# Layer 1's factors in short rows, POOL's additions per sample and new orders in a four-layer graph kernel

## The chip, the cores and the metric

One Trainium2 chip, all 8 of its cores. Every core runs the same program on its own eighth of the batch and exchanges nothing with the others. The metric is the device time in microseconds (us) of the slowest core; 105.14 us is the median of three runs of the kernel before.

## The reference

64 samples, each with 128 nodes of 256 features, an adjacency `adj` of 128 x 128 and a mask, go through four graph layers. Each layer is preceded by a normalisation and followed by the residual addition:

```python
h = jnp.maximum(_layernorm(x, axis=-1), 0.0);  x = x + L0(h, adj, nodemask)
...                                             # the same with L1, L2, L3
def L0(X):   # Wqk -> q, k;  v = X @ Wv
    w = mask * einsum('bid,bid->bi', q, adj @ (k * mask)) / sqrt(256)
    return softmax(w, axis=1)[:, :, None] * v
def L1(x):   # query, key, value, each with a bias
    weight = adj * exp(query @ key.T)
    return (weight / weight.sum(2)) @ value
def L2(x):   # s = (x @ w) @ a;  A = leaky(8 tanh((s_i + s_j) / 8));  exp(A) * adj, normalised, @ x @ w
...
def L3(x):   # H = (adj != 0): h = relu(conv(x, W1, b1)); layer norm with gamma, beta; y = conv(h, W2, b2)
    return y + x
```

## The kernel before

A core holds eight samples as four pairs (`.0` to `.3` in the orders, g in the code; `_a` and `_b` are the samples of a pair). Nodes lie on the 128 partitions. Nothing is looped: `ORDER` lists, for each of five engines, the steps in the order in which that engine's queue gets them, and every step waits on semaphores for its inputs. An engine never skips ahead, so a step that waits holds everything behind it. SP's list is the order in which the loads are issued.

Products that must be accurate are made of three matmuls: factor and activation are each split into a high and a low part (`_hi`, `_lo`; ACT makes the high one, DVE or POOL the low one), and low x high, high x low and high x high are summed.

Layer 0 works with m0 = Wq Wk' (step `m0`, tile `raw_0`), so that the score of a node is h m0 times the gathered neighbours g0. `turn0` transposes h through TensorE, `hi0`/`lo0` split it, `masked` scales the adjacency with mask and `rstd` (tile `adm`, on POOL), `gather0` multiplies it with h, `gathered0` copies g0 out. `project0_a` and `project0_b` multiply a sample with m0 and Wv at once, in rows of 512 columns (tiles `mv_hi`, `mv_lo`). `w0` on DVE makes the scores, then `turn_w`, `wrow`, `exp0`, `prow`, `turn_soft` and `soft` make the softmax, and `x1` adds the layer's result.

Layer 1 uses m1 = Wk' [Wq bq] (step `m1`, tile `raw_1`, 257 columns with the bias as the last); `vecs` makes the bias vectors out of the same tile. `hi_m1`, `lo_m1` and `out_vecs` copy both out of PSUM. Layer 1 goes on with `mix1`, `values1`, `scores1` (it reads hT, which POOL's `full1` adds up from its two parts) and `average1`; `x2` adds `xb`, which POOL's `xv` made of the residual and a bias. In layer 3 POOL's `xb` and `xbh` do the like for the end.

At the end `second` multiplies the hidden layer, `turn_sq` transposes its summed squares, `var_h` on DVE makes the variance, POOL the `rstd_h`, DVE's `z` the normalised product, `scatter` the last product and `out` the sum that is stored.

```python
m1_bank = [flat(3 - c, B, D + 1) for c in range(C)]
raw = [sb(f"raw_{g}", [P, 1024 + (C if g == 1 else 0)]) for g in range(NG)]
...
WARM_UPS = 9
```

## Time and profile before

| | |
|---|---|
| median of 3 runs (lowest to highest) | 105.14 us (104.71 to 105.85) |
| the profiled execution | 105.0 us, span of its slowest core 103.2 us, all cores 102.0 to 103.2 us |
| busy: PE, DVE, ACT, POOL | 95.9, 82.1, 72.0, 68.7 us |
| TensorE's granted clock, core 4 | 1.000 |
| read from HBM | 5.39 MB |

The span runs from the first to the last instruction of a core; the profiled execution's own time is 1.8 us longer than the longest span. PE is TensorE, DVE is VectorE, ACT is ScalarE, POOL is GpSimd, SPq is the queue that issues the transfers. Busy time of PE is modelled for pipelined matmuls, and an fp32 matmul appears as two passes.

### The profile page before, as it was taken

How to read it: one execution, taken by the hardware profiler on the slowest of the kernel's cores; microseconds unless marked ns; L12 is line 12 of the kernel's file. 1: busy time of each engine (PE TensorE's matmuls, PEld its weight loads, DVE VectorE, ACT ScalarE, POOL GpSimd, SP SyncE). 2: the span in 40 equal slices, each digit the busy share in tenths (PEclk: the TensorE clock that was granted, in tenths of full speed). 3: DMA queues.
4: the chain of work that ended last, by engine and by line, in shares of the span. 5: the costliest groups of instructions: out<-in, count | busy, mean ns of one | idle time of the engine just before them, and what ended most of it. 6: DMA issues, size and time to landing. Idle time of an engine off the chain costs nothing.

```text
span 103.2 us, 2270 instructions; the slowest of 8 cores (102.0 to 103.2 us)
## 1 busy us (share of the span) xinstructions
PE 95.9 (93%) x656; PEld 87.0 (84%) x656; DVE 82.1 (80%) x393; ACT 72.0 (70%) x181; POOL 68.7 (67%) x91
## 2 busy tenths in 40 slices
PE   6986699999999999999999998999999999999960
PEld 6965488778788999999999986997999999999920
DVE  0052597899989989999999899988978957789990
ACT  4025285677549875799995999999989999991000
POOL 4011676587979999799948744550689596779810
PEclk9999999999999999999999999999999999999999
DMA  3999999610000000000000000000000000002025
GB/s 56 260 212 277 338 385 321 192 56 2 0 0 3 0 3 6 3 0 0 0 0 6 0 0 0 0 0 10 0 0 3 0 0 0 6 0 102 0 105 203
DMA packets 3728, 6.58 MB, mean 64 GB/s; under 512 B 514, under 2 KB 2050, under 8 KB 3716
## 3 DMA queue, kind: packets, MB, share of 16 engines
q1 hardware_dynamic: 3716, 6.44, 20.3%
q8 instruction: 5, 0.08, 0.4%
q14 instruction: 7, 0.06, 0.3%
HBM read 5.39 MB, written 1.05 MB: 62 GB/s over the span
## 4 chain that ended last, share of the span: by engine, by line
PE 79%; DMA 8%; DVE 4%; SPq 2%; issue 2%; ACT 1%; POOL 1%; DVEq 0%; ACTq 0%; POOLq 0%
PE psum L872 71%; PE psum L868 8%; DMA cols<-in_cols_dram 8%; DVE XA L676 1%; ACT H L445 1%; DVE H L671 1%; DVE hidden_lo L650 1%; POOL adm L382 1%; PE psum L1006 1%; SPq L265 0%; SPq L271 0%; SPq L263 0%; SPq L261 0%; SPq L269 0%; DVEq L94 0%
## 5 line engine op out<-in xcount | busy, mean ns | idle before, releaser
L323 POOL TENSOR_TENSOR rstd<-var,minus_half 128x2 f32<-128x2 f32 x16 | 11.5, 717 | 13.8 <-DVE var L623 13.7
L642 DVE TENSOR_TENSOR hT_lo<-psum,hT_hi 128x512 fp32r<-128x512 f32 x16 | 10.9, 679 | 1.3 <-ACT hT_hi L594 0.7
L445 ACT ACTIVATE H<-XA,nmr 128x256 f32<-128x256 f32 x16 | 7.3, 506 | 5.5 <-DVE nmr L629 5.3
L455 ACT ACTIVATE hT_hi<-psum 128x512 fp32r<-128x512 f32 x12 | 7.1, 593 | 4.4 <-PE psum L868 4.4
L872 PE MATMUL psum<-pw_lo,hidden_hi 128*128 128x258 f32 x32 | 9.7, 302 | 0.2 <-DVE hidden_lo L650 0.2
L872 PE MATMUL psum<-hT_lo,pw_hi 128*128 128x256 f32 x32 | 9.5, 296 | 0.0
L872 PE MATMUL psum<-pw_hi,hidden_lo 128*128 128x258 f32 x32 | 9.0, 283 | 0.0
L872 PE MATMUL psum<-pw_hi,hidden_hi 128*128 128x258 f32 x32 | 9.0, 282 | 0.0
L872 PE MATMUL psum<-hT_hi,pw_lo 128*128 128x256 f32 x32 | 9.0, 280 | 0.0
L872 PE MATMUL psum<-hT_hi,pw_hi 128*128 128x256 f32 x32 | 8.9, 279 | 0.0
L416 POOL TENSOR_TENSOR xb<-XB,rows 128x512 f32<-128x512 f32 x4 | 5.4, 1342 | 5.3 <-DVE XB L843 5.3
L872 PE MATMUL psum<-vy,eb 128*128 128x257 f32 x32 | 8.3, 380 | 0.0
L868 PE MATMUL psum<-ident,H 128*128 128x128 f32 x48 | 7.1, 275 | 1.1 <-ACT H L445 1.1
L868 PEld LDWEIGHTS psum<-ident,H 128*128 128x128 f32 x48 | 5.5, 141 | 2.3 <-issue 1.1
L474 ACT ACTIVATE raw<-psum,cols 128x256 f32<-128x256 f32 x16 | 6.7, 475 | 0.7 <-PE psum L872 0.3
L872 PE MATMUL psum<-mv_lo,hT_hi 128*128 128x512 f32 x16 | 6.9, 433 | 0.0
L485 ACT ACTIVATE hidden_hi<-psum,cols 128x256 fp32r<-128x256 f32 x16 | 6.8, 487 | 0.0
L650 DVE TENSOR_TENSOR hidden_lo<-raw,hidden_hi 128x512 fp32r<-128x512 f32 x8 | 5.7, 732 | 1.2 <-ACT raw L474 0.8
L397 POOL TENSOR_TENSOR squares<-squares 128x512 f32<-128x512 f32 x4 | 5.2, 1291 | 2.1 <-ACT squares L493 2.1
L420 POOL TENSOR_TENSOR xb<-xb,XA 128x512 f32<-128x512 f32 x4 | 5.1, 1280 | 2.2 <-ACT XA L450 2.2
L872 PEld LDWEIGHTS psum<-pw_lo,hidden_hi 128*128 128x128 f32 x32 | 6.0, 189 | 0.5 <-issue 0.4
L872 PE MATMUL psum<-mv_hi,hT_hi 128*128 128x512 f32 x16 | 6.3, 393 | 0.0
(170 smaller groups left out, 361.0 us busy)
## 6 DMA issues: line engine op xcount, KB each, us to landing
raw<-in_w_dram SPq DMA_DIRECT2D x2, 512.0 KB, 10.4
XA<-in_x_dram SPq DMA_DIRECT2D x3, 256.0 KB, 8.2
out_dram<-XA SPq DMA_DIRECT2D x3, 256.0 KB, 2.2
raw<-in_wqk_dram SPq DMA_DIRECT2D x1, 513.0 KB, 7.0
raw<-in_wqk_dram SPq DMA_DIRECT2D x1, 512.0 KB, 4.3
adjT<-in_adjT_dram SPq DMA_DIRECT2D x4, 128.0 KB, 8.2
wv<-in_wv_dram SPq DMA_DIRECT2D x2, 256.0 KB, 8.5
adj<-in_adj_dram SPq DMA_DIRECT2D x1, 512.0 KB, 11.8
```

What stands on the lines that cost most here:

```text
L323: gp.tensor_tensor(rstd[g][:, :], var[g][:, :], minus_half[:, :], ALU.pow).then_inc(s_ln[g], 1)
L397: gp.tensor_tensor(sq[:, 0:2, :, :], sq[:, 0:2, :, :], sq[:, 2:4, :, :], ALU.add).then_inc(s_sqsum, 1)
L416: gp.tensor_tensor(xb[g][:, :, :], XB[g][:, :, :], wide(b2_bc), ALU.add).then_inc(s_xb, 1)
L420: gp.tensor_tensor(xb[g][:, :, :], xb[g][:, :, :], XA[g][:, :, :], ALU.add).then_inc(s_xbh, 1)
L445: last = sc.activation(H[g][:, b, :], X[l][g][:, b, :], ACT.Relu, bias=nmr[g][:, b:b + 1])
L455: sc.activation(hT_hi[g][:, :, :, :], quarters(g, A), ACT.Copy).then_inc(s_hi[l], 1)
L474: last = sc.activation(hidden[g][:, k, :, :], src[:, i, :, :], ACT.Relu, bias=b1_col[:, k:k + 1])
L485: last = sc.activation(hidden_hi[g % 2][:, k, :, :], src[:, i, :, :], ACT.Relu, bias=b1_col[:, k:k + 1])
L642: v.tensor_tensor(hT_lo[g][:, :, :, :].rearrange("p c b n -> p (c b n)"), flat(g, A), hT_hi[g][:, :, :, :].bitcast(F32).rearrange("p c b n ...
L650: v.tensor_tensor(hidden_lo[g % 2][:, half, :, :], hidden[g][:, half, :, :], hidden_hi[g % 2][:, half, :, :].bitcast(F32), ALU.subtract).t ...
L868: return nc.tensor.transpose(dst, src, ident[:, :])
L872: last = mm(dst, a, b, start=(i == 0), stop=(i == len(terms) - 1))
```

## The change

Six edits, and new orders for all five engines.

- Layer 1's load writes four rows of 1024 bytes for each partition in place of one of 4104 bytes. The two bias columns no longer come with it: POOL copies them from `cols` in the step `bqk`, which now stands ahead of everything else in POOL's list, and `m1` waits for that copy too.
- Layer 0's factor is loaded in two halves, and `m0` is two steps, one for each half.
- Pair 0's `project0` becomes `query0` (columns of m0) and `value0` (columns of Wv), 256 columns each. `query0` no longer waits for Wv's parts; `x1` waits for `value0`.
- POOL's `full1`, `xv`, `xb` and `xbh` work on one sample at a time, and who reads them waits for one sample.
- `var_h` is divided: `mean_sq`, which needs the turned squares only, and the rest. The factor -1/512^2 moves into a column of `w32_p`, so that one DVE instruction for each sample is gone. For pair 3 the turned squares go to PSUM tile 0.
- `m0` and `m1` use other PSUM banks, so `turn0.2` waits until `m1` is copied out.

```diff
 "sync":
-  wqk0 x_a x_b wqk1 adjT.0 cols wv0 x.1 mask_rows x.2 adjT.1 x.3 w2 rows adjT.2 wv1 adjT.3 w31 w32 adj
+  x_a wqk0_a x_b cols wqk0_b adjT.0 mask_rows wqk1 x.1 x.2 adjT.1 wv0 x.3 adjT.2 adjT.3 wv1 rows w31 w32 w2 adj
...
-        m1_bank = [flat(3 - c, B, D + 1) for c in range(C)]
+        m1_bank = [flat(2, (A, B)[c], D + 1) for c in range(C)]
...
-                    sp.dma_start(raw[1][:, :], wqk1_in).then_inc(s_wqk1, 16)
+                    sp.dma_start(wqk1[:, :, 0:D], wqk1_in).then_inc(s_wqk1, 16)
...
                     pool.wait_ge(s_cols, 16)
+                    gp.tensor_copy(wqb1[:, :, D], bq_col).then_inc(s_bq, 1)
                     gp.tensor_tensor(bqk[:, :], bq_col, bk_col, ALU.mult).then_inc(s_bqk, 1)
...
-                gp.tensor_tensor(hT[g][:, :, :, :], hT_hi[g][:, :, :, :].bitcast(F32),
-                                 hT_lo[g][:, :, :, :].bitcast(F32), ALU.add).then_inc(s_full, 1)
+                gp.tensor_tensor(hT[g][:, :, b, :], hT_hi[g][:, :, b, :].bitcast(F32),
+                                 hT_lo[g][:, :, b, :].bitcast(F32), ALU.add).then_inc(s_full, 1)
...
+            def hidden_mean_square(b, g):
+                if g < NG - 1:
+                    dve.wait_ge(s_z_mm[b], g + 1)
+                dve.wait_ge(s_sq_mm, g + 1)
+                v.tensor_scalar(hT[g][:, 0, b, :], turned_squares(g, b), 1.0 / DH, 0.0, ALU.mult, ALU.add,
+                                accum_out=mean_square[g][:, b:b + 1]).then_inc(s_lnh[g][b], 1)
...
-                v.tensor_scalar(minus_scaled, own(g, b, D, 1), -1.0 / (DH * DH), None, ALU.mult)
...
+                    if g == 2:
+                        pe.wait_ge(s_lo_of["m1"], 1)
+                        pe.wait_ge(s_vecs, 1)
...
+                    if step == f"query0_{'ab'[b]}":
+                        ready("m0")
+                        pe.wait_ge(s_lo[0], 1)
+                        pe.wait_ge(s_g0, 1)
+                        project(own(0, b, 0, D), 0, b, m0_p).then_inc(s_tv0_mm[b], 1)
+                    if step == f"value0_{'ab'[b]}":
+                        ready("wv0")
+                        pe.wait_ge(s_w0[b], 1)
+                        if b == 1:
+                            pe.wait_ge(s_wrow, 1)
+                        project(own(0, b, D, D), 0, b, wv0_p).then_inc(s_v0_mm, 1)
...
                     pe.wait_ge(s_wqk1, 16)
+                    pe.wait_ge(s_bq, 1)
```

What stands on PE after the warm-ups in the kernel before; `raw_1` with 257 columns is `m1`, `H_0,adm_0` is `gather0.0`, the three rows behind it are `vecs` and the beginning of `project0_a.0`:

```order
L872 MATMUL psum_3<-raw_0 128x256 x4
L868 MATMUL psum_0<-ident,H_0 128x128 x4
L872 MATMUL psum_3<-raw_1 128x257 x2
L872 MATMUL psum_2<-raw_1 128x257 x2
L872 MATMUL psum_0<-H_0,adm_0 128x256 x2
L872 MATMUL psum_2<-cols,raw_1 128x1 x4
L872 MATMUL psum_2<-bqk,ones 128x1
L872 MATMUL psum_0<-mv0_lo,hT_hi_0 128x512
```

The same place on PE in the kernel after:

```order
L951 MATMUL psum_3<-raw_0 128x256 x4
L885 MATMUL psum_0<-ident,H_0 128x128 x4
L889 MATMUL psum_0<-H_0,adm_0 128x256 x2
L889 MATMUL psum_2<-raw_1 128x257 x4
L889 MATMUL psum_2<-cols,raw_1 128x1 x4
L889 MATMUL psum_2<-bqk,ones 128x1
L889 MATMUL psum_0<-mv0_lo,hT_hi_0 128x256
```

`gather0.0` moved ahead of `m1`, and the first products with m0 have 256 columns; the value products of pair 0 stand further back, behind `turn0.2` and `turn_w.0`.

ACT in the kernel before, from the copy of m1 on (`H_3` is `norm0.3`, `tT_2` is `gathered0.2`, `pwv1_hi` and `pw2_hi` are `hi_wv1` and `hi_w2`):

```order
L502 ACTIVATE m1_hi<-psum_2 128x256
L455 ACTIVATE hT_hi_1<-psum_1 128x512
L450 ACTIVATE tT_1<-psum_1,rstd_1 128x256 x2
L445 ACTIVATE H_2<-XA_2,nmr_2 128x256 x2
L445 ACTIVATE H_3<-XA_3,nmr_3 128x256 x2
L536 ACTIVATE erow_0,esum_0<-wrow_0,nmax_0 2x128
L455 ACTIVATE hT_hi_2<-psum_2 128x512
L429 ACTIVATE pwv1_hi<-wv1 128x516
L429 ACTIVATE pw2_hi<-w2 128x516
L450 ACTIVATE tT_2<-psum_2,rstd_2 128x256 x2
```

ACT in the kernel after, the same place (`mv0_hi<-wv0` is `hi_wv0`, `pw31_hi` is `hi_w31`):

```order
L514 ACTIVATE m1_hi<-psum_2 128x256 x2
L441 ACTIVATE mv0_hi<-wv0 128x2x256
L457 ACTIVATE H_2<-XA_2,nmr_2 128x256 x2
L467 ACTIVATE hT_hi_1<-psum_1 128x512
L462 ACTIVATE tT_1<-psum_1,rstd_1 128x256 x2
L548 ACTIVATE erow_0,esum_0<-wrow_0,nmax_0 2x128
L467 ACTIVATE hT_hi_2<-psum_2 128x512
L441 ACTIVATE pwv1_hi<-wv1 128x516
L441 ACTIVATE pw31_hi<-raw_2 128x1024
L457 ACTIVATE H_3<-XA_3,nmr_3 128x256 x2
L462 ACTIVATE tT_2<-psum_2,rstd_2 128x256 x2
```

`hi_w31`, which waits for a load of 512 KB, moved ahead of `norm0.3`; `hi_wv0` moved ahead of `norm0.2`.

DVE at the end of the kernel before, from the last variance on (`mv_3` to `var_3` are `var_h_b.3`, `XA` are the `out` steps):

```order
L658 TENSOR_SCALAR mv_3<-psum_3 128x1
L659 TENSOR_SCALAR hT_3,mean_square_3<-psum_3 128x128
L662 SCALAR_TENSOR_TENSOR var_3<-psum_3,mv_3,mean_square_3 128x1
L665 TENSOR_SCALAR var_3<-var_3 128x1
L676 TENSOR_TENSOR XA_1<-psum_1,xb_1 128x256 x2
L671 SCALAR_TENSOR_TENSOR H_3<-psum_3,rstd_h_3,bw2 128x256 x2
L676 TENSOR_TENSOR XA_2<-psum_2,xb_2 128x256 x2
L676 TENSOR_TENSOR XA_3<-psum_3,xb_3 128x256 x2
```

The same end on DVE in the kernel after:

```order
L676 SCALAR_TENSOR_TENSOR var_3<-psum_3,mean_square_3 128x1
L679 TENSOR_SCALAR var_3<-var_3 128x1
L690 TENSOR_TENSOR XA_2<-psum_2,xb_2 128x256
L685 SCALAR_TENSOR_TENSOR H_3<-psum_3,rstd_h_3,bw2 128x256 x2
L690 TENSOR_TENSOR XA_2<-psum_2,xb_2 128x256
L690 TENSOR_TENSOR XA_3<-psum_3,xb_3 128x256 x2
```

Two instructions of the last variance and pair 1's two outputs are no longer here; on PE pair 1's `scatter` moved ahead of the last `second` accordingly.

## Rows read from the trace of the kernel before

**Rows 1.** Page, part 4: the chain that ended last, shares by engine.

```profile
PE 79%; DMA 8%; DVE 4%; SPq 2%; issue 2%; ACT 1%; POOL 1%; DVEq 0%; ACTq 0%; POOLq 0%
```

**Rows 2.** Stages of core 4: start:end, length, busy us per engine (instructions), clock, DMA.

```profile
14.20:25.00 10.80, 10.76 (x57) 8.55 (x56) 9.76 (x59) 7.64 (x21) 7.75 (x15) 1.00 0.58 182
...
35.00:45.00 10.00, 10.00 (x78) 9.59 (x77) 9.22 (x50) 7.35 (x20) 9.40 (x12) 1.00 0.01 3
...
60.00:65.00 5.00, 4.50 (x33) 3.97 (x33) 4.81 (x24) 4.80 (x15) 1.89 (x2) 1.00 0.00 0
```

**Rows 3.** Chain of waits in order of time: start us, length us, what.

```profile
0.74 0.39 SPq L269
...
2.12 0.43 SPq L271
...
3.06 7.92 DMA cols<-in_cols_dram
...
14.26 1.64 PE psum L872 x6
...
74.99 4.59 PE psum L872 x36
```

**Rows 4.** Timeline of the first stage: start, length, engine, line, operation [idle before].

```profile
7.32 0.71 POOL L323 TENSOR_TENSOR rstd<-var,minus_half 128x2 f32<-128x2 f32 x1 [5.46 <-DVE var L623]
...
9.16 2.00 PE L872 MATMUL psum<-raw 128*128 128x257 f32 x8 [0.41 <-DMA raw<-in_wqk_dram]
...
11.38 0.61 POOL L382 TENSOR_TENSOR adm<-adjT,mr 128x256 f32<-128x256 f32 x1
...
11.95 0.19 POOL L346 TENSOR_TENSOR bqk<-cols 128x2 f32<-128x2 f32 x1
...
13.07 0.95 PE L872 MATMUL psum<-cols,raw 128*128 128x1 f32 x8
...
15.63 0.72 DVE L686 TENSOR_TENSOR m_lo<-psum,m_hi 128x256 fp32r<-128x256 f32 x2
```

**Rows 5.** Page and issues of single transfers: KB, then us from issue to landing.

```profile
GB/s 56 260 212 277 338 385 321 192 56 2 0 0 3 0 3 6 3 0 0 0 0 6 0 0 0 0 0 10 0 0 3 0 0 0 6 0 102 0 105 203
...
raw<-in_wqk_dram SPq DMA_DIRECT2D x1, 512.0 KB, 4.3
...
raw<-in_wqk_dram SPq DMA_DIRECT2D x1, 513.0 KB, 7.0
...
raw<-in_w_dram SPq DMA_DIRECT2D x1, 512.0 KB, 9.4
```

**Rows 6.** Timeline of POOL, and the scores on PE.

```profile
31.76 1.29 POOL L327 TENSOR_TENSOR hT<-hT_hi,hT_lo 128x512 f32<-128x512 f32 x1
...
34.85 1.06 PE L872 MATMUL psum<-hT,tT 128*128 128x128 f32 x8
...
39.86 1.28 POOL L413 TENSOR_TENSOR xb<-XB,rows 128x512 f32<-128x512 f32 x1
...
93.91 0.74 POOL L399 TENSOR_TENSOR squares<-squares 128x256 f32<-128x256 f32 x1
```

**Rows 7.** Timeline of the end on PE and DVE.

```profile
96.72 1.89 PE L872 MATMUL psum<-H,G 128*128 128x256 f32 x8
...
96.92 0.16 DVE L658 TENSOR_SCALAR mv<-psum 128x1 f32<-128x1 f32 x1
...
97.32 0.22 DVE L662 SCALAR_TENSOR_TENSOR var<-psum,mv,mean_square 128x1 f32<-128x1 f32 x1
...
99.09 1.40 DVE L676 TENSOR_TENSOR XA<-psum,xb 128x256 f32<-128x256 f32 x4
```

**Rows 8.** Timeline: the issue of layer 3's factor, and two steps of ACT.

```profile
10.65 0.56 SPq L287 DMA_DIRECT2D raw<-in_w_dram  x1
...
19.13 0.91 ACT L445 ACTIVATE H<-XA,nmr 128x256 f32<-128x256 f32 x2 [0.26 <-DVE nmr L629]
...
31.19 1.04 ACT L429 ACTIVATE pw_hi<-raw 128x1024 fp32r<-128x1024 f32 x1
```

187 lines of the change are left out of this document (101 added, 86 removed).

## The prediction

> **What bounds the kernel now.** I read the chain of waits first: by its shares, PE holds 79% of the span and the transfers 8% [rows 1]. Then the stages, to see where PE's time is PE's own: from 14.2 us on its busy time equals the length of the stage (10.76 of 10.80, 10.00 of 10.00), with 0.5 us idle in the stage at 60 us, and the granted clock is 1.00, the higher of its two levels [rows 2]. In the same stages DVE (9.76 of 10.80) and at 35 us POOL (9.40 of 10.00) have little left, so they follow PE closely but do not hold it. Third, the beginning of the chain: before PE's unbroken work at 14.26 stands the transfer of `cols`, which lands at 3.06 + 7.92 = 10.98 us [rows 3], and behind it POOL's `adm`, the gather and `vecs` [rows 4]. So the kernel is a start of 14.26 us that the loads set, 82 us of PE, and an end on DVE. PE's products are the same ones after the change. The time can therefore move by the start, by the end, and by pauses that new orders close or open.
>
> **The start.** In the kernel before, m1 needs 2.00 us from the landing of its factor, the gather 1.1 us from the end of `adm` (11.38 + 0.61) to the start of `vecs`, and `vecs` 1.2 us from 13.07 to 14.26 [rows 3, 4]. After the change the gather stands before m1, so the products with m0 begin 3.2 us (2.00 + 1.2) after the later of two events.
>
> The first is the landing of layer 1's factor. Before, it is fourth in SP's list and lands at 2.12 + 7.0 = 9.1 us with 1,281 KB issued up to it; layer 0's factor, 512 KB, lands at 0.74 + 4.3 = 5.0 us [rows 3, 5]. Now it is eighth: counting the sizes in the new list, 1,424 KB. At the old pace, 769 KB in 4.1 us, the 912 KB beyond the first 512 take 4.9 us: 9.9 us. At the pace of the slices around 12 us, 338 to 385 GB/s, where the rows of the loads are 1 to 3 KB, they take 2.6 us: 7.6 us. The slice in which the 4,104-byte rows move has 212 GB/s [rows 5]. I take 8.9: shorter rows help, but the bytes still move in the early stretch.
>
> The Trainium skill, page "DMA: Bandwidth & Descriptors", section "Why small descriptors are slow (HBM only)", states a fixed overhead of about three cycles for each packet, so four short rows should cost more than one long one: by that rule an estimate is 512 x 35 against 128 x 132 cycles, 6% more, so the factor would land 0.3 us after the 9.9 of the old pace, and the sum below would be 104.1 us. The trace leans the other way, with 212 GB/s for the long rows against 338 to 385 GB/s later, but other things differ between these slices too.
>
> The second event is the end of `gather0.0`. `cols` moves from sixth to fourth place, with 524 KB up to it. It cannot land before 5.0 us; before, it landed 1.9 us after the factor issued two places ahead, so 5.0 to 6.9. POOL now does `bqk` first, which holds `rstd0.0` behind it: three small instructions (0.19 busy each), 0.8 with the gaps as I estimate from the 0.4 us between the landing at 10.98 and `adm` at 11.38, which hold one of them; then rstd 0.71; then the scale and `adm`, 0.9; then 1.1 for the gather. That is 3.5 us after `cols`, 8.5 to 10.4 us; I take 9.4. So the products begin at 9.4 + 3.2 = 12.6 us instead of 14.26: **-1.7 us**. At best both events come at 8.5 and it is -2.6; if the factor lands as late as `cols` did with as many bytes ahead (11.0), it is 0.
>
> **What could eat the head start.** `query0` needs only m0. Wv now has 2,320 KB issued up to it, 1,677 before, and is wanted only for `value0`, behind `turn0.2`; with the pace above it lands about 12.5, before PE has even begun `turn0.1`, so 0. `turn0.2` now waits for `lo_m1` and the vectors, and `turn_w.0` and `value0` are queued behind it on PE; DVE's `lo_m1` is 0.72 us [rows 4] and comes after one score and the vectors. Bounds 0 and 0.7; I take **+0.2**, nearer the lower one, since PE has a turn and a gather to do meanwhile. `x1` waits for both `value0` and holds the statistics on DVE; the softmax ends later than `value0_b`, so 0. Pair 0's products are 24 of 256 columns in place of 12 of 512. Six of 512 take 1.64 us and 36 of 256 to 258 take 4.59 [rows 3]: 24 x 0.128 = 3.1 against 12 x 0.27 = 3.3, so 0, with -0.2 and +0.2 as ends. On ACT `hi_w31` moves ahead of `norm0.3`: 1.04 us of ACT [rows 8], covered as long as its load is there, see the second rival.
>
> **POOL.** Sixteen more instructions of 256 columns. A pair of them costs between 2 x 0.61 (the `adm` row) and 2 x 0.74, against 1.28 for one of 512 [rows 4, 6]: -0.06 to +0.20 us for each of 16, eight of which fall into the stretch where POOL is 94% busy. At the upper end that is 1.6 us against 0.6 us idle in 10. The sums are early, though: `full1.0` ends at 33.05 and its scores start at 34.85, 1.8 us of cover [rows 6], and the head start moves both. On the path I take **0**, with +1.0 as the upper bound and -0.3 as the lower, where a sample's sum that comes earlier shortens a pause.
>
> **The end.** After the last `second` DVE works from 96.92 to 100.49 [rows 7]. The multiplication and the mean square (96.92 to 97.32) fall out of this: -0.4. Two of six outputs move ahead: 2 x 0.35, -0.7. Against that PE does two scatters before the last `second`: 4 of the 8 passes that take 1.89 us, at most +0.9, less if they fill pauses. From -1.1 to +0.5, I take **-0.3**. The wait of `turn_sq.3` for pair 0's outputs holds the last `second` behind it, but those outputs lie two pairs back.
>
> **Sum.** 105.0 - 1.7 + 0.2 - 0.3 = 103.2 us against the profiled execution; that one is 0.1 below the median of 105.14, so **103.3 us**. Its own band is 102.4 to 104.0. A change of 1% (1.05 us) is about what a measurement of this kernel can tell from none.
>
> **Rivals.**
> 1. *The head start never comes.* The factor lands at 9.9 to 11.0 us because the eighth place costs more than short rows give, or `cols` with its 96-byte rows still trails the others. Then the start saves 0 to 1.2 us: 103.8 to 105.0, likeliest 104.6. For it: the 1.9 us by which `cols` trails now, and 143 KB more ahead of the factor. Against it: 212 GB/s is the lowest of the full slices. Chance 0.20. The Trainium skill's rule on packets makes this case.
> 2. *Slower: `hi_w31` waits in front of `norm0.3`.* Layer 3's factor lands at 10.65 + 9.4 = 20.05 us now; 3,984 KB are issued up to it in the new list, 4,241 in the old. Behind it ACT has 1.04 + 0.91 us [rows 5, 8] until h of pair 3 is there. PE wants it at about 12.6 + 3.1 + 3.3 for the products of pairs 0 and 1 + 2.8 for turns, gathers and short waits (an estimate), 21.8. From a landing at 19.9 us on it costs; at 21.6 the head start is gone; at 22.8 the time is 106.2. For it: nothing else of ACT can pass. Against it: fewer bytes ahead than now. Chance 0.07.
> 3. *POOL becomes the bound.* If each pair of additions costs 0.2 more and the long products with beta and gamma do not shift, `rstd` and the sums come up to 1 us late between 25 and 55 us, and PE waits: 104.3. DVE, at 9.22 to 9.76 of 10, would have the same effect if it cannot follow. For it: the stage rows. Against: their own inputs come earlier too. Chance 0.15.
> 4. *More than forecast.* Both events at 8.5 us and the 0.5 us idle at 60 us closed: 105.1 - 2.6 - 0.5 - 0.3 = 101.7. Chance 0.12.
>
> **How the numbers follow.** The forecast has 0.46. Faster by over 1% (below 104.09): 0.46 + 0.12, 0.05 of the first rival and 0.03 of the third, 0.66. Slower by over 1% (above 106.19): the second rival's 0.07 and 0.02 each of the first and third, 0.11. Within 1%: the rest, 0.23. The range goes from the fourth rival's 101.7 to above the third with the upper ends of the unknown costs, the start saving nothing, +0.7 for `turn0.2` and nothing else: 105.1 + 0.7 = 105.8. I give 101.6 to 105.8.
>
> **What would show it.** In the trace after, the first product of m0's low part with h begins near 12.6 us; m1 between 9.0 and 9.8, after `gather0.0`; layer 1's factor lands near 8.9; ACT has no wait of over 0.5 us for the load of layer 3's factor; POOL's additions of 256 columns take 0.6 to 0.74 us; PE is idle for less than 1 us from there to the last `second`; and that ends about 3.1 us before the last output. A first product after 13.8 us, PE idle for over 2 us in between, or a clock that falls to its lower level in the gaps before m1, would make the prediction wrong.

## The result, and the profile after

The changed kernel is **slower**: 106.64 us (median of four runs, 106.61 to 106.81) against 105.02 us of the kernel before beside it, a ratio of 1.0178 with a 95% interval of 1.0146 to 1.021. The forecast was 103.3 us with a range of 101.6 to 105.8, and 0.11 on slower by over 1%. The profiled execution took 106.8 us with a span of 105.0 us. In some executions a core runs its beginning at the lower clock and ends some 2 us late; an execution over 1.5% above the fastest of its kernel, or with one half of the chip over 1% slower than the other, is left out of all ratios and, in the experiments, of the times given, so this effect stays in where it is common (e3, e4, e8, e15, e16).

Three numbers for each core hold the whole account, and all experiments below are read by them: when the **first product** with m0's low part begins, the **middle** from there to the start of the last product of `second`, and the **end** from there to the end of the span. On the slowest core before: 14.26 + 82.34 + 6.60 = 103.2 us. On the slowest core after: 13.86 + 85.23 + 5.91 = 105.0 us. So the start gave 0.4 us where 1.7 was forecast, the end gave 0.7, and the middle, in which PE's work is the same but for pair 0's queries by halves and two scatters, took 2.9 us more. A first product behind 13.8 us and PE idle for over 2 us behind it (2.19 here) are two of the prediction's own signs of being wrong.

The loads first, of the kernel after: the page's bytes per slice of 2.6 us, then the issue of layer 1's factor (KB, and us from issue to landing), and in the chain what followed it.

```profile
GB/s 52 192 219 291 300 357 184 307 131 29 0 0 3 0 3 6 3 0 0 0 6 0 0 0 0 0 3 0 6 0 3 0 0 0 6 100 0 100 11 192
```

```profile
raw<-in_wqk_dram SPq DMA_DIRECT2D x1, 512.0 KB, 7.0
```

```profile
3.98 6.96 DMA raw<-in_wqk_dram
10.98 4.53 PE psum L889 x30
...
23.33 1.06 issue
24.39 0.63 PE psum L885 x4
```

The first two slices move less than before [rows 5], 52 and 192 against 56 and 260 GB/s, and the factor lands at 3.98 + 6.96 = 10.94 us. Before, it landed at 9.1 on the slowest core, from which the prediction was worked out; on all eight cores it landed at 8.9 to 10.1 (median 9.5) before, and at 9.2 to 11.3 (median 10.9) after. The timeline of the start (start, length, engine, line, operation, idle before and what ended it) shows that the rest came close to what was worked out:

```profile
7.70 0.61 POOL L393 TENSOR_TENSOR adm<-adjT,mr 128x256 f32<-128x256 f32 x1
...
8.62 1.03 PE L889 MATMUL psum<-H,adm 128*128 128x256 f32 x4
...
10.98 2.00 PE L889 MATMUL psum<-raw 128*128 128x257 f32 x8 [1.33 <-DMA raw<-in_wqk_dram]
...
12.82 0.95 PE L889 MATMUL psum<-cols,raw 128*128 128x1 f32 x8
...
13.86 0.36 PE L889 MATMUL psum<-mv_lo,hT_hi 128*128 128x256 f32 x1
```

`adm` ends at 8.31 instead of 11.99 [rows 4] and the gather at 9.65, but PE then waits 1.33 us for the factor, and m1, the vectors and the first product follow it as closely as before.

The largest single loss of the middle lies in one place. Timeline of SP and ACT, to be held against rows 8:

```profile
10.26 0.43 SPq L300 DMA_DIRECT2D raw<-in_w_dram  x1
...
22.44 1.06 ACT L441 ACTIVATE pw_hi<-raw 128x1024 fp32r<-128x1024 f32 x1 [3.04 <-DMA raw<-in_w_dram]
...
23.40 0.89 ACT L457 ACTIVATE H<-XA,nmr 128x256 f32<-128x256 f32 x2
...
24.39 0.63 PE L885 MATMUL psum<-ident,H 128*128 128x128 f32 x4 [1.06 <-issue]
```

Layer 3's factor is issued as early as before (10.26 against 10.65) and lands at 22.4 us. The 20.05 us that the prediction took for it is the landing on one core of the kernel before, and an early one: on all eight it landed at 19.6 to 22.4 us before (median 21.2) and at 20.1 to 22.5 after (median 21.8). Before, nothing waited for it at that time, so neither its lateness nor its spread cost anything. Now `hi_w31` stands in front of `norm0.3` and waits 3.04 us for it, `norm0.3` begins at 23.40 instead of 19.13, and `turn0.3` on PE, which needs that h, comes after a pause of 1.06 us. The stages (start:end, length, busy us of PE, PEld, DVE, ACT, POOL, clock, DMA) show PE's idle time, which over the whole middle is 2.19 us here and was 0.76 before:

```profile
20.00:25.00 5.00, 3.94 (x23) 3.17 (x22) 3.73 (x24) 2.56 (x6) 3.95 (x7) 1.00 0.42 145
...
35.00:45.00 10.00, 10.00 (x80) 9.51 (x78) 9.04 (x50) 7.88 (x22) 9.82 (x12) 1.00 0.01 3
...
60.00:65.00 5.00, 4.68 (x35) 4.25 (x34) 4.39 (x24) 5.00 (x15) 2.68 (x4) 1.00 0.00 0
70.00:75.00 5.00, 4.42 (x35) 4.04 (x34) 4.76 (x16) 4.57 (x14) 3.55 (x4) 1.00 0.02 5
```

The same wait reaches PE on other cores in part by a second way. On core 7 the pause ahead of `turn0.3` is only 0.17 us, and PE pauses again at 30.7 us, for DVE:

```profile
25.38 1.90 POOL L365 TENSOR_TENSOR raw<-raw,cols 128x1024 f32<-128x1024 f32 x1
25.64 1.93 DVE L714 CUSTOM_DVE_ANT_0 w2a<-w,rows 128x256 f32<-128x256 f32 x1
...
27.36 1.35 POOL L368 TENSOR_TENSOR raw<-raw 128x512 f32<-128x512 f32 x1
27.49 1.50 DVE L714 CUSTOM_DVE_ANT_0 w2a<-w,rows 128x256 f32<-128x256 f32 x1
...
30.68 0.27 PE L885 MATMUL psum<-ident,w 128*2 128x128 f32 x1 [0.94 <-DVE w L758]
```

In the kernel before, each of DVE's two instructions took 0.42 us:

```profile
20.93 0.42 DVE L700 CUSTOM_DVE_ANT_0 w2a<-w,rows 128x256 f32<-128x256 f32 x1
```

On seven cores each of the two ends only some 0.2 us after POOL has begun its next instruction, and on core 0 the second does; before, POOL had only small ones beside them, of 128 x 2. That POOL holds them up is the likely reading, but no run moves these instructions apart. Where ACT does not wait (e1), the two take 0.54 and 2.10 us, and PE is idle for 0.08 us at most between 20 and 34 us, so DVE's delay alone cost PE nothing there. In the kernel after, PE's idle time in this stretch is 1.1 us on seven cores, although ACT waits for 2.1 us on some of them and 3.0 on others.

POOL is busier (9.82 of 10 us in the stage at 35 us, 9.40 before [rows 2]), yet PE does not wait there at all. POOL's groups of the kernel after (busy us, mean ns of one):

```profile
L428 POOL TENSOR_TENSOR xb<-XB,rows 128x256 f32<-128x256 f32 x8 | 6.8, 853 | 0.7 <-DVE XB L858 0.7
L425 POOL TENSOR_TENSOR xb<-XB,rows 128x256 f32<-128x256 f32 x8 | 6.0, 748 | 0.0
L432 POOL TENSOR_TENSOR xb<-xb,XA 128x256 f32<-128x256 f32 x8 | 5.8, 730 | 3.7 <-ACT XA L462 3.7
L340 POOL TENSOR_TENSOR hT<-hT_hi,hT_lo 128x256 f32<-128x256 f32 x8 | 5.7, 728 | 0.3 <-DVE hT_lo L654 0.3
```

The end, against rows 7: the variance starts without a multiplication ahead of it, and after the last two `H` three outputs stand instead of four.

```profile
99.21 1.02 PE L889 MATMUL psum<-H,G 128*128 128x256 f32 x4
99.41 0.22 DVE L676 SCALAR_TENSOR_TENSOR var<-psum,mean_square 128x1 f32<-128x1 f32 x1 [0.16 <-PE psum L889]
...
101.09 1.34 DVE L690 TENSOR_TENSOR XA<-psum,xb 128x256 f32<-128x256 f32 x3
```

The same execution holds a comparison of its own: its eight cores run the same program, and on core 0 the loads landed earlier.

```profile
core 0: 102.3 us, clock 0.995
...
core 5: 105.0 us, clock 1.000
```

Core 0, timeline of the start and of ACT:

```profile
9.88 1.90 PE L889 MATMUL psum<-raw 128*128 128x257 f32 x8
...
12.66 0.36 PE L889 MATMUL psum<-mv_lo,hT_hi 128*128 128x256 f32 x1
...
20.08 1.06 ACT L441 ACTIVATE pw_hi<-raw 128x1024 fp32r<-128x1024 f32 x1 [1.88 <-DMA raw<-in_w_dram]
```

There the factor was in time for m1 at 9.88 (it landed at 9.2), the first product came at 12.66, which is what was forecast, layer 3's factor landed at 20.1, and the middle took 83.99 us instead of 85.23. On the seven other cores m1 began at 10.4 to 11.4. The kernel's time is that of its slowest core, so one early core gives nothing, but it says where to look: at the landings.

### The profile page after: what moved, and what is told of

Its sections match the earlier page's. It is cut to its first block, busy times and chain, and to the rows that moved or that the text cites. A ratio compares the mean times of both kernels' runs of the same rounds, so it can differ in the third digit from the quotient of the medians.

```text
span 105.0 us, 2324 instructions; the slowest of 8 cores (102.3 to 105.0 us)
## 1 busy us (share of the span) xinstructions
PE 96.4 (92%) x668; PEld 87.9 (84%) x668; DVE 83.5 (80%) x385; ACT 71.7 (68%) x181; POOL 72.4 (69%) x108
## 3 DMA queue, kind: packets, MB, share of 16 engines
q1 hardware_dynamic: 4244, 6.44, 20.1%
## 4 chain that ended last, share of the span: by engine, by line
PE 77%; DMA 7%; DVE 4%; issue 4%; ACT 3%; SPq 3%
PE psum L889 69%; PE psum L885 7%; DMA raw<-in_wqk_dram 7%; DVE hidden_lo L662 1%; DVE eb L821 1%; DVE XA L690 1%; ACT ea L567 1%; ACT H L457 1%; PE psum L1045 1%; ACT r L564 1%; DVE H L685 0%; ACT vy L573 0%; ACT hT_hi L467 0%; SPq L276 0%; SPq L282 0%
## 5 line engine op out<-in xcount | busy, mean ns | idle before, releaser
L336 POOL TENSOR_TENSOR rstd<-var,minus_half 128x2 f32<-128x2 f32 x16 | 12.3, 770 | 14.4 <-DVE var L635 14.4
L654 DVE TENSOR_TENSOR hT_lo<-psum,hT_hi 128x512 fp32r<-128x512 f32 x16 | 10.9, 680 | 2.8 <-ACT hT_hi L606 1.4
L432 POOL TENSOR_TENSOR xb<-xb,XA 128x256 f32<-128x256 f32 x8 | 5.8, 730 | 3.7 <-ACT XA L462 3.7
L889 PE MATMUL psum<-mv_lo,hT_hi 128*128 128x512 f32 (+1 forms) x20 | 7.7, 386 | 0.0
L428 POOL TENSOR_TENSOR xb<-XB,rows 128x256 f32<-128x256 f32 x8 | 6.8, 853 | 0.7 <-DVE XB L858 0.7
L889 PE MATMUL psum<-mv_hi,hT_lo 128*128 128x512 f32 (+1 forms) x20 | 7.0, 348 | 0.0
L889 PE MATMUL psum<-mv_hi,hT_hi 128*128 128x512 f32 (+1 forms) x20 | 6.9, 347 | 0.0
## 6 DMA issues: line engine op xcount, KB each, us to landing
adj<-in_adj_dram SPq DMA_DIRECT2D x1, 512.0 KB, 13.4
```

The source lines that it names most:

```text
L336: gp.tensor_tensor(rstd[g][:, :], var[g][:, :], minus_half[:, :], ALU.pow).then_inc(s_ln[g], 1)
L428: gp.tensor_tensor(xb[g][:, b, :], XB[g][:, b, :], b2_bc, ALU.add).then_inc(s_xb, 1)
L432: gp.tensor_tensor(xb[g][:, b, :], xb[g][:, b, :], XA[g][:, b, :], ALU.add).then_inc(s_xbh, 1)
L654: v.tensor_tensor(hT_lo[g][:, :, :, :].rearrange("p c b n -> p (c b n)"), flat(g, A), hT_hi[g][:, :, :, :].bitcast(F32).rearrange("p c b n ...
L889: last = mm(dst, a, b, start=(i == 0), stop=(i == len(terms) - 1))
```

## The theories

**Theory.** The kernel lost its time to loads that land later than forecast: layer 1's factor at 10.9 instead of 8.9 us took the head start away, and layer 3's factor, for which `hi_w31` waits ahead of `norm0.3`, cost the middle over 1 us. **Rivals:** POOL's split additions, or the new orders of PE, DVE and ACT as such, cost the middle; and for the start, that the rows of 1,024 bytes slow the transfers rather than the bytes ahead of the factor.

The table has for each kernel the medians of the eight cores of its profiled execution, and the ratio to the kernel before. Kernels that were timed together share the runs of the kernel before.

| kernel | first product | middle | end | ratio (95%) |
|---|---|---|---|---|
| before | 13.94 | 82.34 | 6.47 | 1 |
| after | 13.82 | 85.09 | 5.73 | 1.0178 (1.0146 to 1.021) |
| e1_w31_back | 13.90 | 83.79 | 5.76 | 1.0067 (1.0026 to 1.0108) |
| e14_w31_sooner | 13.54 | 83.77 | 5.73 | 1.0083 (1.0048 to 1.0118) |
| e2_pairs | 13.73 | 83.99 | 5.72 | 1.0107 (1.006 to 1.0153) |
| e3_factor_sixth | 15.69 | 83.65 | 5.73 | 1.0281 (1.0169 to 1.0394) |
| e4_sixth_and_back | 16.43 | 83.49 | 5.70 | 1.0269 (1.0189 to 1.0349) |
| e5_long_rows | 13.41 | 83.51 | 5.64 | 1.0011 (0.9966 to 1.0057) |
| e10_short_factor | 13.29 | 83.67 | 5.66 | 1.0035 (0.9999 to 1.0071) |
| e6_cols_early | 13.82 | 82.33 | 6.49 | 0.9969 (0.9905 to 1.0033) |
| e7_short_rows | 13.71 | 82.25 | 6.47 | 0.9936 (0.9875 to 0.9998) |
| e8_old_orders | 15.79 | 83.24 | 6.55 | 1.0166 (1.0033 to 1.0299) |
| e9_query_first | 11.14 | 87.56 | 5.67 | 1.0137 (1.006 to 1.0213) |
| e11_scatters_back | 13.29 | 83.03 | 6.39 | 1.001 (0.9973 to 1.0048) |
| e13_halves_after | 12.81 | 84.70 | 5.68 | 1.0032 (0.9997 to 1.0067) |
| e12_factor_halves | 13.27 | 82.38 | 6.57 | 0.9937 (0.9886 to 0.9989) |
| e15_two_issuers | 14.65 | 82.28 | 6.47 | 1.0182 (1.0117 to 1.0247) |
| e16_two_issuers_after | 16.70 | 83.38 | 5.65 | 1.0368 (1.0293 to 1.0444) |

## Experiments on the middle

**e1_w31_back.** One step of ACT moved back:

```
-        hi_w31 norm0.3 gathered0.2 exp0.1 hi0.3 gathered0.3 gram_out.0 norm1.0 hi1.0 exp0.2 norm1.1 u1.0
+        norm0.3 gathered0.2 exp0.1 hi0.3 gathered0.3 gram_out.0 norm1.0 hi1.0 exp0.2 hi_w31 norm1.1 u1.0
```

> The changed kernel with one step moved: on ACT, `hi_w31` stands behind `exp0.2` again instead of ahead of `norm0.3`. Theory (the wait of 3.0 us that ACT spends in front of `norm0.3` for the load of layer 3's factor is what the middle lost): `norm0.3` starts at about 20 us instead of 23.4, PE has no pause of 1 us at 23 us, and the stretch from the first product with m0 to the last product of `second` shrinks from 85.2 us to 83.5 to 84.2; the time 105.2 to 105.7 against 106.6. Rival (the middle lost its time to POOL's split additions and the other orders): the pause at 23 us goes and is given back by 60 us, the stretch stays above 84.8, the time 106.3 to 106.7.

The time was 106.2 us, the ratio 1.0067. Stages and ACT of core 5 in this kernel:

```profile
20.00:25.00 5.00, 5.00 (x29) 4.16 (x27) 4.62 (x28) 3.61 (x11) 3.95 (x8) 1.00 0.50 161
```

```profile
19.98 0.91 ACT L457 ACTIVATE H<-XA,nmr 128x256 f32<-128x256 f32 x2 [1.25 <-DVE nmr L641]
```

`norm0.3` begins at 19.98, the pause is gone, and the middle is 83.38 to 83.98 us on all cores, as the theory said. The time came down by less than half of what it said. In this profiled execution the slowest core's first product began as late as 15.46 us, as the same list of loads landed differently; whether that holds for the other executions no trace shows, and the kernel before, too, took 0.2 to 0.3 us longer beside this run. By the ratios the step is worth 1.1%.

**e14_w31_sooner.** Is it the place on ACT or the late load? The step stays, the load moves:

```
-        x_a wqk0_a x_b cols wqk0_b adjT.0 mask_rows wqk1 x.1 x.2 adjT.1 wv0 x.3 adjT.2 adjT.3 wv1 rows w31 w32
+        x_a wqk0_a x_b cols wqk0_b adjT.0 mask_rows wqk1 x.1 x.2 adjT.1 wv0 x.3 adjT.2 adjT.3 wv1 w31 rows w32
```

> The changed kernel with one load moved: layer 3's factor ahead of `rows`; `hi_w31` stays ahead of `norm0.3` on ACT. If the loss of the middle is the wait for that load, the factor lands at 18.5 to 20 us instead of 21.2 to 22.5, the wait on ACT falls from 1.9 to 3.0 us to under 1 us, PE's pause at 23 us goes, and the time is that of `e1_w31_back`, 105.8 to 106.3. If it is the work of `hi_w31` itself ahead of `norm0.3` (1.06 us on ACT), the time stays at 106.4 to 106.8.

106.0 us, ratio 1.0083. On core 2:

```profile
10.09 0.64 SPq L300 DMA_DIRECT2D raw<-in_w_dram  x1
...
19.69 1.04 ACT L441 ACTIVATE pw_hi<-raw 128x1024 fp32r<-128x1024 f32 x1
```

No wait at all, on this core or any other, and a middle of 83.77 us (median), the same as in e1. So the loss is the landing, and the step's own 1.04 us on ACT costs nothing there. Two experiments that share no edit give 1.3 us of the middle.

**e2_pairs.** POOL's sums by pairs again:

```
-        gp.tensor_tensor(hT[g][:, :, b, :], hT_hi[g][:, :, b, :].bitcast(F32),
-                         hT_lo[g][:, :, b, :].bitcast(F32), ALU.add).then_inc(s_full, 1)
+        gp.tensor_tensor(hT[g][:, :, :, :], hT_hi[g][:, :, :, :].bitcast(F32),
+                         hT_lo[g][:, :, :, :].bitcast(F32), ALU.add).then_inc(s_full, 1)
...
```

> The changed kernel with POOL's sums `full1`, `xv`, `xb` and `xbh` again one instruction of 512 columns for each pair, at the place of the first half. Theory (the wait for layer 3's factor): POOL's busy time falls from 72.4 to about 69 us, the wait of 3.0 us on ACT stays, the time 106.2 to 106.7. Rival (POOL's split is what the middle lost): the stretch from the first product with m0 to the last of `second` falls by 1.0 us or more, the time 105.0 to 105.7.

106.6 us, in the theory's range. POOL's busy time fell from 72.4 to 69.2 us. But the middle's median fell too, by 1.1 us to 83.99, and that is the rival's sign. An earlier landing does not explain it: layer 3's factor lands at 22.1 us in the median here and at 21.8 in after, and ACT waits for it on seven cores. On cores that waited as long in both kernels the middle is shorter with pairs: 84.03 against 84.76 on core 4 (2.46 and 2.53 us of waiting), 83.97 against 85.24 on core 7 (2.13 in both). PE is idle there for 0.6 and 0.4 us between 20 and 34 us, not 1.1. On cores 1 and 2, which waited 3.3 and 3.5 us, it is 84.8 and 84.7 (and 86.6 on core 5, which waited 3.9 and lost some of its clock later on).

So without the wait the split costs nothing that these runs can tell, as e1 has it and a middle of 83.8. Beside the wait it may cost 0.7 to 1.3 us, which rests on two pairs of cores of single executions. The 1.3 us that e1 and e14 win back then belong to the wait and the split together; that the wait is needed for them, these two show. The ratio, 1.0107, lies below that of after by more than the theory asked; the intervals touch (1.006 to 1.0153 and 1.0146 to 1.021).

**e8_old_orders.** All edits of the code, in the orders of before (with `cols` third and `bqk` first):

```
-        x_a wqk0_a x_b cols wqk0_b adjT.0 mask_rows wqk1 x.1 x.2 adjT.1 wv0 x.3 adjT.2 adjT.3 wv1 rows w31 w32
+        wqk0_a wqk0_b x_a cols x_b wqk1 adjT.0 wv0 x.1 mask_rows x.2 adjT.1 x.3 w2 rows adjT.2 wv1 adjT.3 w31
...
-        m0_a m0_b turn0.0 gather0.0 m1 vecs query0_a query0_b turn0.1 gather0.1 turn0.2 turn_w.0 value0_a
+        m0_a m0_b turn0.0 m1 gather0.0 vecs query0_a turn0.1 gather0.1 query0_b project0_a.1 turn_w.0 value0_a
...
```

> All edits of the changed kernel's code (both factors in short rows, layer 0's in two loads, the queries by halves, POOL's additions per sample, the mean square apart), in the orders of the kernel before on all engines, with the loads of `e7_short_rows`. Theory (the middle's other 1.2 to 1.5 us, which is there without the wait for layer 3's factor too, comes from the new orders of PE, DVE and ACT): the middle from the first product with m0 to the last of `second` is 82.2 to 82.7 us, the time that of `e7_short_rows` less 0 to 0.4 for the shorter end. Rival (the edits themselves cost it, POOL's instructions above all): the middle is 83.0 to 84.0, the time 0.7 to 1.5 longer than `e7_short_rows`.

The theory that the rest of the middle's loss comes from the new orders does not hold as it stood: with the old orders the middle is 83.24 us, 1.0 more than in e7 below, which has these orders without the other edits. Where that 1.0 us lies is read from two cores with the same first product (14.12 and 14.13 us). The chain of core 7 here:

```profile
24.67 2.71 PE psum L889 x14
...
41.95 3.15 PE psum L889 x24
```

and of core 1 in e7:

```profile
23.75 2.72 PE psum L873 x14
...
41.01 4.06 PE psum L873 x30
```

At 24 us the edits are 0.92 us behind, at 42 us 0.94: nearly all is lost in the first ten microseconds behind the first product, and nothing between 24 and 42 us, where POOL's split sums run. That agrees with e1, where they run without the wait. In the first ten microseconds pair 0's queries by halves stand in an order that was not made for them; that they are the cause is argued and was not tried. The time, 107.7 us, is longer still because the first product is late (15.79); as in e3 below, the clock fell ahead of it on six of the eight cores.

**e11_scatters_back.** The two scatters of pair 1 behind the last `second` again (from e5 below):

```
-        second_a.2 scatter_a.1 scatter_b.1 second_a.3 turn_sq.3 second_b.3 scatter_b.2 scatter_a.2 scatter_a.3
+        second_a.2 second_a.3 turn_sq.3 second_b.3 scatter_a.1 scatter_b.1 scatter_b.2 scatter_a.2 scatter_a.3
...
-        out_a.0 lo_h_0.3 z_a.1 lo_h_1.3 z_b.1 mean_sq_b.2 var_h_b.2 out_a.1 out_b.1 mean_sq_a.2 var_h_a.2
-        z_b.2 mean_sq_a.3 mean_sq_b.3 var_h_a.3 z_a.2 var_h_b.3 out_b.2 z_a.3 z_b.3 out_a.2 out_a.3 out_b.3
+        out_a.0 lo_h_0.3 z_a.1 lo_h_1.3 z_b.1 mean_sq_b.2 var_h_b.2 mean_sq_a.2 var_h_a.2 z_b.2 mean_sq_a.3
+        mean_sq_b.3 var_h_a.3 z_a.2 var_h_b.3 out_a.1 out_b.1 z_a.3 z_b.3 out_b.2 out_a.2 out_a.3 out_b.3
```

> The kernel of `e5_long_rows` with the two scatters of pair 1 behind the last `second` again, and DVE's two outputs of pair 1 behind the last variance. If a scatter ahead of `second` costs PE its full time (4 passes, 0.95 us in all) and the outputs moved ahead save DVE less: the last `second` ends 0.9 us earlier, the end behind it is 0.4 to 0.9 longer, the time 0 to 0.5 less. By the forecast's sum for the end (the outputs moved ahead are worth 0.7 and the passes fill pauses): the time 0.2 to 0.7 more.

The middle is 0.5 us shorter, the end 0.75 longer, and the time the same as e5's (ratios 1.001 and 1.0011). Neither expectation is confirmed against the other: what the middle gains the end loses.

## Experiments on the start

**e3_factor_sixth** and **e4_sixth_and_back.** Layer 1's factor two places forward, alone and with e1's edit:

```
-        x_a wqk0_a x_b cols wqk0_b adjT.0 mask_rows wqk1 x.1 x.2 adjT.1 wv0 x.3 adjT.2 adjT.3 wv1 rows w31 w32
+        x_a wqk0_a x_b cols wqk0_b wqk1 adjT.0 mask_rows x.1 x.2 adjT.1 wv0 x.3 adjT.2 adjT.3 wv1 rows w31 w32
```

> The changed kernel with layer 1's factor loaded sixth, ahead of adjT.0 and the mask's rows, instead of eighth. Both theories: the factor lands 1.0 to 1.5 us earlier, near 9.7, and the first product with m0 begins at 12.6 to 13.2 us instead of 13.9. Theory (the wait for layer 3's factor holds `norm0.3` at 23.4 whatever the start does): the gain is lost again at the pause of PE at 23 us, which grows, and the time is 106.3 to 106.7. Rival (the wait is not what sets the time): the gain of the start comes through, 105.5 to 105.9.

> Both of the two edits before: layer 1's factor loaded sixth and `hi_w31` behind `exp0.2`. Theory (the wait for layer 3's factor): now the start's gain comes through as well, so it is worth more here than alone, 104.3 to 104.9. Rival: the gain of the one without the other, 105.5 to 105.9.

Both missed: 108.6 us each. Chain and stages of core 2 in e3:

```profile
3.73 6.97 DMA adjT<-in_adjT_dram
...
11.79 4.34 PE psum L889 x14
```

```profile
9.70:11.79 2.09, 0.00 (x0) 0.03 (x1) 1.00 (x8) 1.08 (x2) 0.81 (x2) 1.00 0.92 276
12.73:15.71 2.98, 2.98 (x9) 2.37 (x8) 2.87 (x23) 1.75 (x4) 1.16 (x3) 0.57 1.03 346
```

The factor does land sooner, but adjT.0 behind it at 10.7 us, so `adm`, the gather and all that follows are late: the same bytes in another order end at about the same time (10.7 against the factor's 10.9 in after). The second row shows a price that none of the theories had. PE was idle for 2.09 us ahead of the gather, and in the stretch in which m1 ran the granted clock was 0.57, mostly the lower of its two levels, so m1 took 3 us instead of 2. On four of the eight cores in e3 and on six in e4 the clock fell like that. In the kernel after, PE's pause of 1.33 us ahead of m1 left the clock at 1.00. The length of the pause alone does not decide it: on core 1 of e3 PE paused for 3.23 us ahead of the gather and the clock stayed at 1.00, and on core 6 it was 0.58 over the 2 us behind a pause of 1.04 us, ahead of m0.

**e5_long_rows** and **e10_short_factor.** Both from e1. In e5 both factors come in long rows, layer 0's in one load at the head:

```
-        x_a wqk0_a x_b cols wqk0_b adjT.0 mask_rows wqk1 x.1 x.2 adjT.1 wv0 x.3 adjT.2 adjT.3 wv1 rows w31 w32
+        wqk0 x_a x_b cols adjT.0 mask_rows wqk1 x.1 x.2 adjT.1 wv0 x.3 adjT.2 adjT.3 wv1 rows w31 w32
...
-                    sp.dma_start(wqk1[:, :, 0:D], wqk1_in).then_inc(s_wqk1, 16)
+                    sp.dma_start(raw[1][:, :], wqk1_in).then_inc(s_wqk1, 16)
```

and e10 is e5 with the last edit undone.

> The changed kernel with `hi_w31` behind `exp0.2` (as in the first experiment) and both layers' factors in long rows again: layer 0's in one load of 4,096-byte rows, first in the list, layer 1's in 4,104-byte rows with its bias columns, seventh to be issued but for the mask's rows. Theory A (the short rows at the beginning slow the transfers, 144 to 219 GB/s between 2.6 and 7.9 us against 212 to 260 before): the factor lands at 9.5 to 10.2 us instead of 11 to 12.5, the first product with m0 begins at 12.6 to 13.3 on the slowest core, and with a middle of 83.4 to 84.0 the time is 103.9 to 104.7. Theory B (it is the bytes ahead, and rows do not matter): the factor lands at 10.8 to 12, the first product begins at 13.8 to 15.5, the time 105.8 to 106.5.

> The kernel of `e5_long_rows` with layer 1's factor in rows of 1,024 bytes and its bias columns copied in by POOL; layer 0's factor stays one load of long rows. If short rows slow the transfer, the factor lands 0.4 to 1.0 us later than the 9.8 to 11.5 of `e5_long_rows` and the time is that much longer. If only the bytes ahead count, the landing and the time are those of `e5_long_rows` within 0.3 us, and what `e5_long_rows` gained over `e1_w31_back` belongs to layer 0's factor in one load at the head of the list.

e5 took 105.5 us and e10 105.4, between what either theory said for e5; m1 began at 9.8 to 11.5 us (median 10.6) with the long rows and 10.0 to 11.1 (10.5) with the short ones. So rows of 1,024 against 4,104 bytes make no difference that these runs can tell. What e5 gained over e1, 0.6% by the ratios with intervals that overlap, goes with layer 0's factor in one load at the head of the list. The kernels that begin with loads of 128, 256, 128 and 12 KB have their first product at 13.5 to 13.9 us in the medians (after, e1, e2, e14), those with the one load at 13.3 to 13.4 (e5, e10, e11), about 0.4 us apart. The edit also doubles that factor's rows, from 2,048 to 4,096 bytes, so the order of the loads, their number and their rows are not told apart here.

**e6_cols_early** and **e7_short_rows.** The same question in the kernel before:

```
-        wqk0 x_a x_b wqk1 adjT.0 cols wv0 x.1 mask_rows x.2 adjT.1 x.3 w2 rows adjT.2 wv1 adjT.3 w31 w32 adj
+        wqk0 x_a cols x_b wqk1 adjT.0 wv0 x.1 mask_rows x.2 adjT.1 x.3 w2 rows adjT.2 wv1 adjT.3 w31 w32 adj
...
-        rstd0.0 masked.0 bqk lo_wv0 rstd0.1 masked.1 scaled.0 scaled.1 rstd0.2 masked.2 rstd0.3 masked.3
+        bqk rstd0.0 masked.0 lo_wv0 rstd0.1 masked.1 scaled.0 scaled.1 rstd0.2 masked.2 rstd0.3 masked.3
```

and for e7 also the factor's short rows:

```
-                    sp.dma_start(raw[1][:, :], wqk1_in).then_inc(s_wqk1, 16)
+                    sp.dma_start(wqk1[:, :, 0:D], wqk1_in).then_inc(s_wqk1, 16)
...
+                    gp.tensor_copy(wqb1[:, :, D], bq_col).then_inc(s_bq, 1)
```

> The kernel before with one step of its own moved: `cols` is loaded third instead of sixth, and POOL's `bqk` stands first; m1 stays ahead of `gather0.0`. By either theory of the rows: `adm` no longer waits for `cols`, m1 ends at about 11.2 us, the gather at 12.3, the first product with m0 begins at 13.2 to 13.5 instead of 14.26, the middle stays 82.3 us, and the time is 104.0 to 104.6 against about 105.2. If the later loads only take the place of `cols`, 105.0 to 105.4.

> The kernel of `e6_cols_early` with layer 1's factor in rows of 1,024 bytes and its bias columns copied in by POOL, nothing else. Theory A (short rows slow the transfers): the factor lands 0.4 to 1.0 us later than in `e6_cols_early`, and the time is 0.4 to 1.0 us longer. Theory B (rows do not matter): the same landing within 0.3 us, the same time within 0.3 us.

e6 missed its expectation: `cols` came at 5 to 7 us instead of 10 to 11, and the first product moved by 0.1 us (median 13.82), the time by -0.3%, inside its interval. `cols` had been last by little; m1 behind the factor was next. e7 says the same of the rows as e10: m1 begins at 9.8 us (median) against 9.9, and the time is 104.6 against 105.3 us, not longer. The prediction's estimate by the Trainium skill (page "DMA: Bandwidth & Descriptors", section "Why small descriptors are slow (HBM only)") was 0.3 us for the shorter rows; two pairs of kernels show changes of +0.2% and -0.3% with intervals of 0.4 to 0.6% on either side, so such a price is neither shown nor excluded here. It is small beside the 2 us by which the landing was missed.

**e9_query_first.** m1 behind the queries, which do not need it (from e5):

```
-        m0_a m0_b turn0.0 gather0.0 m1 vecs query0_a query0_b turn0.1 gather0.1 turn0.2 turn_w.0 value0_a
+        m0_a m0_b turn0.0 gather0.0 query0_a query0_b m1 vecs turn0.1 gather0.1 turn0.2 turn_w.0 value0_a
...
```

> The kernel of `e5_long_rows` with m1 and `vecs` behind the two halves of pair 0's queries on PE, which need neither; `hi_m1` behind `hi_wv0` on ACT and `w0_b.0` ahead of `out_vecs` on DVE. Theory (the landing of layer 1's factor, after the other 770 KB, sets when PE's unbroken work begins): the queries fill PE's pause before m1, the first product with m0 begins at 10.7 to 11.2 us instead of 12.7 to 14.4, at the latest when m0's low part is there, and what this gains is the pause, 0.6 to 1.6 us, less what `turn0.2` then waits for m1's parts: 104.5 to 105.1 against 105.5. Rival (something else, the softmax chain of pair 0 or the other loads, sets when the work goes on): 105.3 to 105.7.

Both missed: 106.6 us, 1.3% slower than e5. The first product did come at 11.14 us, but behind it (core 4):

```profile
15.44 0.66 ACT L510 ACTIVATE m_hi<-psum 128x256 fp32r<-128x256 f32 x2 [0.96 <-PE psum L885]
...
17.48 0.63 PE L881 MATMUL psum<-ident,H 128*128 128x128 f32 x4 [0.77 <-DVE m_lo L696]
```

`turn0.2` writes where m1 stood, so it needs m1's parts, and these follow m1. Bringing PE's first work forward was worth nothing here, as the chain factor, m1, `hi_m1`, `lo_m1`, `turn0.2` got longer.

**e13_halves_after.** The factor in two loads and m1 in two halves (from e10):

```
-        wqk0 x_a x_b cols adjT.0 mask_rows wqk1 x.1 x.2 adjT.1 wv0 x.3 adjT.2 adjT.3 wv1 rows w31 w32 w2 adj
+        wqk0 x_a x_b cols adjT.0 mask_rows wqk1_a wqk1_b x.1 x.2 adjT.1 wv0 x.3 adjT.2 adjT.3 wv1 rows w31 w32
...
+                        sp.dma_start(wqk1[:, a::C, 0:D], wqk1_in[:, a::C, :]).then_inc(s_wqk1h[a], 16)
```

> The kernel of `e10_short_factor` (the changed kernel with `hi_w31` back and layer 0's factor in one load at the head) with layer 1's factor in two loads, one for each half of the contraction, and m1 in two halves behind `gather0.0`. If the start is set by the landing of the factor's last bytes and by what PE has to do behind it (m1 and the vectors), half of m1 is done before that landing: the first product with m0 begins at 12.2 to 12.9 us instead of 12.9 to 13.9, and the time is 104.3 to 104.9 against 105.4. If m1 is not what the start waits for, as the queries ahead of m1 left the time longer, the first product comes earlier but the time stays at 105.2 to 105.6.

The first product comes 0.5 us sooner (12.81), the middle is 1.0 us longer, the time 105.6 us, equal to e10's by the ratios (1.0032 and 1.0035): the second of the two expectations. The chain of core 3 shows what is late next:

```profile
4.79 6.33 DMA XA<-in_x_dram
...
14.61 1.10 PE psum L889 x4
```

It is the next load, pair 1's x, with its statistics, `rstd`, `adm` and gather behind it. As in e3, the step that was moved ahead met another load.

**e12_factor_halves.** The same in e7, with adjT.0 between the halves and `gather0.0` between the halves of m1:

```
-        wqk0 x_a cols x_b wqk1 adjT.0 wv0 x.1 mask_rows x.2 adjT.1 x.3 w2 rows adjT.2 wv1 adjT.3 w31 w32 adj
+        wqk0 x_a cols x_b wqk1_a adjT.0 wqk1_b wv0 x.1 mask_rows x.2 adjT.1 x.3 w2 rows adjT.2 wv1 adjT.3 w31
...
-        m0 turn0.0 m1 gather0.0 vecs project0_a.0 turn0.1 gather0.1 project0_b.0 project0_a.1 turn_w.0 turn0.2
+        m0 turn0.0 m1_a gather0.0 m1_b vecs project0_a.0 turn0.1 gather0.1 project0_b.0 project0_a.1 turn_w.0
```

> The kernel of `e7_short_rows` (the kernel before with `cols` third, and layer 1's factor in short rows) with that factor in two loads, one for each half of the contraction, adjT.0 between them, and m1 in two halves on PE with `gather0.0` between them. Theory (the landing of the last of the 1.4 MB of the start, and what PE has yet to do behind it, set when the products begin): 1.0 us of m1 and the gather are done before the last half lands, the first product with m0 begins at 12.6 to 13.2 us instead of 13.1 to 14.1, the granted clock stays at its higher level since PE has work in its long pause, and the time is 103.8 to 104.6. Rival (a pair's own chain, from `adm` on, sets the start): the products begin at 13.4 to 14.2 and the time is 104.8 to 105.3.

104.9 us, ratio 0.9937 (0.9886 to 0.9989): faster than before and after by little, not as fast as expected, and equal to e7 (0.9936), on which it builds: the halves gave nothing in time. On the slowest core the next load is again to be seen, Wv of layer 0 by way of POOL's `lo_wv0`:

```profile
14.13 0.47 PE L876 MATMUL psum<-mv_lo,hT_hi 128*128 128x512 f32 x1 [1.41 <-POOL mv_lo L320]
```

**e15_two_issuers** and **e16_two_issuers_after.** Is it SP's pace of issuing? In e12 and e13 ACT issues four of the first loads, beside SP:

```
+            sc.dma_start(XA[0][:, 0, :], x[0][:, 0, :]).then_inc(s_x[0], 16)
+            sc.dma_start(cols[:, :], cols_in).then_inc(s_cols, 16)
+            sc.dma_start(XA[0][:, 1, :], x[0][:, 1, :]).then_inc(s_x0b, 16)
+            sc.dma_start(adjT[0][:, :, :], adjT_in[0]).then_inc(s_adjT[0], 16)
```

> The kernel of `e12_factor_halves` with pair 0's x, `cols` and adjT.0 issued by ACT at its beginning, beside SP, which issues the factors and the rest. If the early loads are short because SP issues one only every 0.47 us, layer 1's factor is issued at 1.2 to 1.8 us instead of 2.6 to 3.9, every later load comes 0.7 to 1.5 us sooner, and the time is 103.4 to 104.3. If the transfers themselves are the limit, the landings stay within 0.4 us and the time is 104.5 to 105.1.

> The same four loads issued by ACT in the kernel of `e13_halves_after`. If SP's pace of issuing is the limit: pair 1's x, which ended last there, lands 0.7 to 1.5 us sooner, and the time is 104.0 to 104.9 against 105.5. If the transfers are the limit: 105.2 to 105.7.

107.9 and 109.6 us, beyond both expectations. Core 5 and the transfers of e15:

```profile
0.73 0.41 ACTq L429 DMA_DIRECT2D XA<-in_x_dram  x1
0.74 0.39 SPq L270 DMA_DIRECT2D raw<-in_wqk_dram  x1
...
7.38 2.40 PE L879 MATMUL psum<-raw 128*128 128x256 f32 x8 [2.17 <-DMA raw<-in_wqk_dram]
```

```profile
XA<-in_x_dram ACTq DMA_DIRECT2D x2, 128.0 KB, 7.0
```

The loads are issued sooner, and those that PE needs first land later: over all eight cores the two loads of pair 0's x take 6.2 us in the median where they took 4.4 in e12, and layer 0's factor ends at 5.3 to 7.5 us (median 6.0) where it ended at 4.2 to 5.3 (4.9). That more is under way beside them is the likely reason. PE then waits longer ahead of m0 or m1, and on three of the eight cores, four in e16, the clock falls as in e3. So SP's pace of issuing is not the limit of this start. The Trainium skill says so too, page "DMA: Bandwidth & Descriptors", section "Issuing engines are not separate DMA queues": transfers begun by several engines run on the same sixteen DMA engines and interleave, and only issue time is saved. The trace agrees: the loads were issued sooner and landed later, and here more was lost than that.

## Why the prediction was wrong, step by step

- **The factor's landing, the start of -1.7 us: wrong.** The step that failed is the one that put the landing at 8.9 us, between 9.9 by the old pace and 7.6 at 338 to 385 GB/s "where the rows of the loads are 1 to 3 KB". It landed at 10.9 us on the slowest core and in the median, so even the old pace was 1.0 us early. It had been read on one core, on which the factor landed at 9.1 before, 0.4 earlier than in the median. Short rows bring no pace that these runs can tell (e7, e10). The early slices are slow with either rows, and the new list lost about 0.4 us more at its head (e5, e10 and e11 against after, e1, e2 and e14). The first rival's landing, 9.9 to 11.0 us, had this right; its time of 104.6 did not come, as it has no loss in the middle. The rest of the step held: the gather ended at 9.65 (forecast 9.4), and the first product came 2.9 us behind the landing (3.2). Start gained: 0.4 us on the slowest core, 0.1 in the medians.
- **The second rival, at 0.07, is what made it slower.** Its mechanism is shown, from the load by way of ACT to `turn0.3`. The forecast left it out by the landing of 20.05 us, which is that of one early core; by the rival's own prices a landing costs from 19.9 us on, and the median of before is 21.2. "Fewer bytes ahead than now" (3,984 KB against 4,241) did not bring the landing forward: it came 0.6 us later in the medians, behind `rows`. The size was off too: between its 21.6 and 22.8 us, a landing at 22.4 gives some 105.8, 0.8 below what was measured. Worth: 1.2 to 1.3 us of the middle, 1.0 to 1.1% of the time (e1, e14), with the part that POOL's split and DVE may have in it (e2).
- **`turn0.2`, +0.2:** right within its bounds. PE has no idle time between 13.86 and 20 us in the kernel after.
- **POOL, 0 on the path:** right where ACT does not wait (e1, e8); beside the wait it is open, with up to about 1 us (e2). Two of the four groups cost what the upper bound of 0.74 us allows (728 and 730 ns each), the others more (748 and 853), so a pair takes 1.46 to 1.71 us against 1.28 to 1.38 for one of 512 before, in all 3.7 us more of POOL. The third rival's 9.76 us of DVE are of 10.80, not of 10 [rows 2].
- **The end, -0.3:** right in sum by luck, as errors of its parts cancel. The end is 0.74 us shorter; of that the outputs moved ahead are 0.75 (forecast 0.7), the mean square taken out of the chain nearly nothing, 6.39 against 6.47 us (forecast 0.4). Against it the two scatters ahead of `second` lengthen the middle by 0.5 (at most 0.9).
- **No term at all:** without the wait, middle and end together are still 0.3 to 0.7 us above the kernel before (89.2 to 89.6 against 88.8 us). By the end's own sum it should be 0.3 less. PE's idle time explains little of it: the stages at 60 and 70 us hold 0.9 us, where before had 0.5 in the first [rows 2] and 0.2 in the other. Pair 0's queries by halves, put at 0, are one candidate (e8). Where the rest lies stays open.

So of 1.8 us by which the profiled execution is longer, the wait for layer 3's factor is 1.2 or 1.3, and of the head start that should have paid for all else 0.4 came.

## What to carry to other kernels

Where a kernel's beginning is paced by its loads, ask of each step that is moved ahead which load it will meet next. Put a landing at the pace at which loads landed in the same stretch of the trace, not at that of a later one, and read it on all cores: the spread of one load was up to 2 us here, and the slowest core of one execution is not the latest for every load. Before a step goes ahead of others in an engine's queue, look when its load lands, even if nothing waits for that load now: `hi_w31` held the rest of ACT's queue behind it for 3 us. Moving a load forward in one stream made another late in e3, and the first work began no sooner.

## What was not expected of the hardware

- The same list of loads lands differently on the eight cores of one execution: m1 began at 9.88 to 11.36 us in the kernel after, 8.99 to 10.14 before. The time is that of the latest.
- A load of 384 KB that copies one row of 3 KB to all partitions (`rows`) landed 2.7 to 3.8 us after the loads ahead of it on the eight cores of the kernel after (median 3.5), and 1.0 to 3.9 us before (median 1.7). With layer 3's factor ahead of it (e14) that factor lands at 17.4 to 19.7 us. Why `rows` is slow was not tried.
- A pause of PE of 2.09 us was followed by a granted clock of 0.57, one of 1.33 us by 1.00; but one of 3.23 us left it at 1.00 too, and one of 1.04 us was followed by 0.58.
- The same DVE instruction of 128 x 256 took 0.42 us on every core of the kernel before, beside short instructions of POOL, and 1.0 to 2.1 us on most cores of the kernel after, beside long ones.
